# Expert weights of a token tile: eight scalar operations with an accumulated sum in place of three wide ones

**Profiler page.** The page is one execution under the profiler, slowest core; times in us unless marked ns, Lnnn a source line. Parts: engine busy times, 40 slices in busy tenths (PEclk is TensorE's granted clock), DMA queues, the critical chain, the costliest instruction groups (busy, mean ns, idle before and its releaser), DMA issues.

```text
span 724.5 us, 12141 instructions
## 1 busy us (share of the span) xinstructions
PE 463.5 (64%) x3688; PEld 369.2 (51%) x3689; DVE 361.0 (50%) x1016; ACT 261.6 (36%) x483; POOL 294.8 (41%) x364
## 2 busy tenths in 40 slices
PE   3857979987912850254128415987398899658881
PEld 1326466574511640234118315976398788648541
DVE  7880678778811941185118101865154455224464
ACT  6841836755710120041114104753243455223310
POOL 8801201200375057304741770047545422664572
PEclk9785986976965555585658757998589999787995
DMA  7498495770291056159112223554255455433322
GB/s 173 168 292 224 173 159 208 249 102 15 53 210 43 2 94 181 58 145 291 65 36 92 82 82 94 177 161 143 73 170 182 158 186 177 130 110 118 110 66 62
DMA packets 107996, 96.20 MB, mean 133 GB/s; under 512 B 34482, under 2 KB 82866, under 8 KB 107954
## 3 DMA queue, kind: packets, MB, share of 16 engines
q1 hardware_dynamic: 94290, 61.95, 32.5%
q0 software_dynamic: 12800, 33.57, 13.8%
q10 hardware_dynamic: 864, 0.14, 0.1%
HBM read 44.25 MB, written 51.38 MB: 132 GB/s over the span
## 4 chain that ended last, share of the span: by engine, by line
PE 36%; another core or an unknown queue 25%; DVE 17%; issue 10%; ACT 5%; DMA 5%; SPq 2%; ACTq 0%; DVEq 0%
PE bank L644 10%; PE bank L664 7%; PE bank L1764 3%; PE bank L655 3%; PE bank L625 3%; DMA kbd<-k_strips 2%; PE bank L1744 1%; DVE x L541 1%; PE bank L1748 1%; ACT amp L451 1%; PE bank L1752 1%; PE bank L1749 1%; PE bank L1751 1%; DVE amp L1148 1%
## 5 line engine op out<-in xcount | busy, mean ns | idle before, releaser
L97 POOL DMA_INDIRECT slot_rows<-xn,rows x128 | 124.0, 969 | 168.1 <-DVE rows L1296 130.3
L425 POOL DMA_INDIRECT vbd<-slot_rows,rows x128 | 124.9, 976 | 150.1 <-DVE x L541 69.0
L644 PE MATMUL bank<-wall,amp 128*128 x512 | 100.4, 345 | 53.2 <-DVE sh_hid L510 49.2
L644 PEld LDWEIGHTS bank<-wall,amp 128*128 128x128 f32 x512 | 86.5, 211 | 58.3 <-issue 57.8
L510 DVE TENSOR_TENSOR sh_hid<-ex,bank 128x176 f32<-128x176 f32 x128 | 40.8, 335 | 147.0 <-ACT ex L445 116.1
L664 PE MATMUL bank<-wall,amp 88*128 x512 | 76.1, 296 | 28.0 <-ACT qs L457 18.9
L664 PEld LDWEIGHTS bank<-wall,amp 88*128 88x128 f32 x512 | 68.8, 209 | 33.2 <-issue 32.9
L445 ACT ACTIVATE ex<-bank 128x176 f32<-128x176 f32 x128 | 38.5, 320 | 87.1 <-PE bank L644 43.1
L436 ACT ACTIVATE amp<-bank 128x512 f32<-128x512 f32 x64 | 38.1, 596 | 68.1 <-issue 24.2
L655 PE MATMUL bank<-ident,sh_hid 128*88 128x128 f32 x256 | 42.4, 293 | 27.7 <-ACT amp L451 16.6
L1764 PE MATMUL bank<-qs,kbd 128*32 128x16 f32 x1024 | 47.7, 250 | 12.2 <-DMA kbd<-k_strips 8.9
(11 more groups left out here) (275 smaller groups left out, 722.1 us busy)
## 6 DMA issues: line engine op xcount, KB each, us to landing
slot_rows<-pos POOLq DMA_DIRECT2D x32, 512.0 KB, 5.9
kbd<-slot_rows SPq DMA_DIRECT2D x64, 256.0 KB
slot_rows<-qs SPq DMA_DIRECT2D x64, 256.0 KB
wall<-in_wpack SPq DMA_DIRECT2D x22, 256.0 KB
q_strips<-wall SPq DMA_DIRECT2D x16, 256.0 KB
qs<-q_strips SPq DMA_DIRECT2D x16, 256.0 KB
k_strips<-wall SPq DMA_DIRECT2D x8, 256.0 KB
kbd<-k_strips SPq DMA_DIRECT2D x16, 128.0 KB
```

The lines of the kernel that those rows point to most:

```text
L97: g.indirect_dma_start(out=slots_d[m // 2][:, :], out_offset=at_k, in_=xn2[:, i, :], in_offset=None)\
L425: nc.gpsimd.indirect_dma_start(out=back[:, m % BACK, :], out_offset=None, in_=slots_d[q // 2][:, :], in_offset=at_k).then_inc(back_in[m % ...
L644: ins = t.matmul(bank[bk + n // 2][:, n % 2 * 2 * NI:(n % 2 + 1) * 2 * NI], slot_xT[:, r4 % 2, n * P:(n + 1) * P], up_cols[:, :, bass.ds(a ...
```

**Timings so far.**

- median of 3 runs: 725.07 us (722.28 to 730.65)
- profiled execution: 726.25 us
- its span: 724.5 us
- instructions: 12141
- TensorE matmul busy: 463.5 us (64%)
- VectorE busy: 361.0 us (50%)
- ScalarE busy: 261.6 us (36%)
- GpSimd busy: 294.8 us (41%)
- mean granted TensorE clock: 0.77 of full speed

**Task.**

```python
topk_w = topk_w / (jnp.sum(topk_w, axis=-1, keepdims=True) + 1e-20)
topk_w = topk_w * ROUTED_SCALE
rw = jnp.zeros((T, E), dtype=scores.dtype).at[jnp.arange(T)[:, None], topk_idx].add(topk_w)
...
expert_out = jax.vmap(lambda gw_, uw_, dw_: _mlp(x, gw_, uw_, dw_))(Wg, Wu, Wd)
routed = jnp.einsum('eth,te->th', expert_out, rw)
```

**Patch.** In the loop of steps 10 to 25, each of the three operations on a [128, 8, 64] tile (compare, multiply, reduce) gives way to a part of eight `scalar_tensor_tensor` operations on [128, 64], one for each rank. Each compares with a scalar of its own per token, multiplies by the share and writes the sum over the 64 experts. Ranks 0 to 3 are issued after the first half of a group's gated rows, ranks 4 to 7 after the second. The semaphore between the three wide operations goes, and each narrow one counts on `wk_ready`.

```diff
-            def hidden(s, r2):
+            def hidden(s, r2, pairs=(0, 1)):
                 bk = up_bank(s) if isinstance(s, int) else 2 + 2 * r2
-                for b in range(2):
+                for b in pairs:
                     dve.wait_ge(gate_ready, 2 * s + b + 1)
...
-            def weights_of(q, i):
+            def weights_of(q, i, ranks):
                 n = q * S + i
-                mine, slots = pos[:, bass.ds(n, 1), :], pos8[:, bass.ds(n, 1), :].rearrange("p a k -> p (a k)")
-                share = rw[:, bass.ds(n, 1), :]
-                dve.wait_ge(wk_ready, n + 1)
-                v.tensor_tensor(match, mine.to_broadcast([P, 8, NE]), slots.unsqueeze(2).to_broadcast([P, 8, NE]),
-                                ALU.is_equal).then_inc(match_ready, 1)
-                dve.wait_ge(match_ready, 2 * n + 1)
-                v.tensor_tensor(match, match, share.to_broadcast([P, 8, NE]), ALU.mult).then_inc(match_ready, 1)
-                dve.wait_ge(match_ready, 2 * n + 2)
+                mine, slots, share = (a[:, bass.ds(n, 1), :].rearrange("p a k -> p (a k)") for a in (pos, pos8, rw))
                 to = wk_rows[:, bass.ds(q, 1), i, :].rearrange("p a k -> p (a k)")
-                v.tensor_reduce(to, match, AX.X, ALU.add).then_inc(wk_ready, 1)
+                if ranks[0] == 0:
+                    dve.wait_ge(wk_ready, 8 * n + 1)
+                for k in ranks:
+                    v.scalar_tensor_tensor(out=match[:, k, :], in0=mine, scalar=slots[:, k:k + 1], in1=share,
+                                           op0=ALU.is_equal, op1=ALU.mult, accum_out=to[:, k:k + 1]).then_inc(wk_ready, 1)
...
                     for k in range(STEPS):
-                        hidden(q * STEPS + WEIGHTS_FROM + k, (WEIGHTS_FROM + k) % 2)
-                        weights_of(q, k)
-                dve.wait_ge(wk_ready, TILES + 1)
+                        for b in range(2):
+                            hidden(q * STEPS + WEIGHTS_FROM + k, (WEIGHTS_FROM + k) % 2, (b,))
+                            weights_of(q, k, range(4 * b, 4 * b + 4))
+                dve.wait_ge(wk_ready, 8 * TILES + 1)
```

More of the change, by code:

```diff
@@ L354, in attention @@
                              "hidT_ready", "down_ps", "slot_y_ready"))
-        match_ready, wk_ready, added, groups_stored, stored = (
-            sem(n) for n in ("match_ready", "wk_ready", "added", "groups_stored", "stored"))
+        wk_ready, added, groups_stored, stored = (
+            sem(n) for n in ("wk_ready", "added", "groups_stored", "stored"))
         PAIRS = S * 8
```

**Estimate beforehand.** The prediction took TensorE's 2.96 us step as the bound, with freed VectorE time worth 0; late second halves added +1.6 to +4 us, partly swallowed by stalls, so about +1 us: 726 us, range 719 to 734.

**Outcome.** Slower: a run takes 0.90% more time than it did.

The changed kernel takes 733.01 us (median of 29 runs, 728.21 to 740.39); the kernel before takes 726.35 us in the 29 runs beside it. The ratio is 1.0090, with a 95% interval of 1.0065 to 1.0115: 0.9% slower, 6.7 us. The profiled execution of the changed kernel took 729.36 us and is thus one of its shorter ones.

A forecast was written before the change was run, and what follows sets the result against it.

The forecast's parts named there:

- a change of less than 1%: Whole kernel: the time stays within 1% of the kernel before, chance 0.66; faster by over 1% 0.14, slower 0.20.
- late second half: Weights' steps: second gated half waits behind four operations, 0.8 to 1.0 us; after two to five stalls, about +1 us.
- The price of a narrow operation: VectorE in the weights' steps: 0.19 to 0.26 us per 64-element operation, 1.5 to 2.1 us a step.
- Freed VectorE time is worth nothing: Weights' steps: up to 0.5 us of VectorE time freed a step, off TensorE's 2.96 us path, gains nothing.
- The rival in which eight operations at 0.345 us each make VectorE's step 3.34 us: Weights' steps: 0.38 us over TensorE's for 16 steps, +6 us, 734 us with late halves; slower by over 1%: 0.20.
- which end on an unknown queue and which no VectorE work feeds: Chain's long waits, such as 6.20 us at 514.17: taken as independent of VectorE's work.

**Why the prediction was right and where it failed.**

The measured 733.01 us is 0.9%, 6.7 us, above the 726.35 us beside it. The forecast was 726 us, 1 us above the kernel before, within a range of 719 to 734 us, and with a change of less than 1% as the likeliest case. Both the range and that case held, and both near their edge: the interval of the ratio (1.0065 to 1.0115) reaches over 1%. Slower was the right way, but the size was about a seventh of what was measured, and it was to come from the late second half of the gated rows, which is not the main cause. So it is partly luck that the time lies in the range.

- **The price of a narrow operation: right.** The forecast put the pitch at 0.19 to 0.26 us, from the add-back's rows. It was 0.21 us, read from four starts in a row, and the eight of a step took 1.65 us in place of 2.07 us. The Trainium skill, VectorE: DVE Perf Modes, section "Two Vector instructions with no wait between them", says that an operation that also writes out its accumulator is two instructions. The trace agrees, with 128 reads of 0.08 us for 128 operations; they lie inside the pitch.
- **Freed VectorE time is worth nothing: right.** The steady step stayed at 2.96 us. With all the weights' operations taken out, the kernel took 1.0047 of the time before, so it gained nothing. The forecast added up busy times, 2.65 us; from start to start VectorE's step took 2.74 us where nothing held it (477.02 to 479.76 us in the kernel before), since a wide operation starts 0.8 us after the last. That still fits in 2.96 us.
- **The rival in which eight operations at 0.345 us each make VectorE's step 3.34 us: didn't occur.** The time came close to its 734 us, but by another way: the operations followed each other at 0.21 us, and groups 10 to 16 of the pipeline, the six steps without a gather, took 17.70 us, 17.72 us before.
- **The late second half: small.** The forecast gave it 0.8 us at each of two to five steps after a stall, about +1 us in the end. With the eight operations moved behind both halves the kernel still took 1.0069 (1.0027 to 1.0110) of the time before, and with the three wide operations kept but the compare moved between the halves 1.0001 (0.9960 to 1.0042). The two profiles with narrow operations and the new order need 0.6 and 1.9 us more from group 10 to 28 than their partners in the old order (87.46 against 86.82, 89.81 against 87.96), the size of the forecast, but the ratios of those kernels don't resolve it.
- **The step that failed: "which end on an unknown queue and which no VectorE work feeds".** The forecast took the long waits in the chain as given. They are waits for TensorE's counts on its semaphores, which come late while GpSimd's gathers run, and they grew when VectorE issued eight narrow operations a step in place of three wide ones: from group 24 to 28 the pipeline took 35.15 us in place of 29.70 us.

The main cause is that VectorE issues eight narrow operations a step in the loop in place of three wide ones; the loss needs neither their work, nor their order, counts or sums. With the weights' work left out and eight operations of a single column in its place, lasting 1.13 us a step, the kernel took 1.0152 (1.0091 to 1.0213) of the time before. With no operation at all in that place it took 1.0047 (1.0008 to 1.0087). These intervals miss each other by only 0.0004, and the two kernels ran on different chips, each beside its own runs of the kernel before; the stage tells them apart better. From group 10 to 28 the first needed 88.08 us and the second 82.68 us, the kernel before 82.47 us and the changed one 89.81 us. In each of the seven kernels with eight narrow operations a step the stage takes 86.8 us or more, in each of the four with at most three wide ones 82.7 us or less; on average they are 5.8 us apart, most of the measured 6.7 us.

How it comes to an end on the path is seen in the trace: in the second run of 16 gathers, the last one before the first add-back, two counts of TensorE get through late in it in place of four (ScalarE's copy of group 22's rows starts at 514.12 us before and at 524.18 us after, where the gathers end 0.6 us apart). More of the pipeline is then left to do at the lower clock (0.50 to 0.52 of 2.4 GHz in both kernels), and the next gather starts 13.28 us after the start of the last one of the run in place of 9.37 us. In all seven kernels with eight narrow operations that copy comes 2.6 to 3.1 us after the end of the gathers, in the other four 2.7 to 14.1 us before it.

Left open: whether it is the number of the operations or their kind, as every kernel with the loss issues `scalar_tensor_tensor` in the loop and no other does; and by which path they hold back TensorE's counts. Running at the same time can't be all of it. The count of the transposes done by 505.1 us was held until 518.38 us, and for the last 7 us of that VectorE issued nothing; it was idle for 14.14 us before this operation:

```profile
525.50 0.34 DVE L510 TENSOR_TENSOR sh_hid<-ex,bank 128x176 f32<-128x176 f32 x1 [14.14 <-ACT ex L445]
```

The instruction fetches in the profile's page are equal in number (23 packets of queue 8 and 19 of queue 14 in both kernels), so more fetching isn't it. A share of the loss may also be the absence of the wide operations with two inputs in SBUF, which draw out a gather that starts during them from 0.95 to as much as 1.44 us: with the wide multiply alone the kernel took 0.9946 (0.9905 to 0.9988), with nothing 1.0047. But pauses of 0.33 us on GpSimd between the gathers of the changed kernel (ratio 1.0061, 1.0010 to 1.0111) left the stage at 89.23 us, and the stage without any wide operation was as short as before. And two ratios are more than their stages explain: the 1.0152 of the one-column kernel (5.6 of 11 us), and the 1.0047 of the kernel without weights, whose stage is 0.2 us longer than before.

**What to carry to other kernels.**

Fewer busy microseconds on an engine off the path can still make a kernel slower: when a few wide operations are cut into many narrow ones, price more than their busy time (here eight operations of one column lengthened the stage as much as eight of 64), above all where another engine's indirect gathers run at the same time. A wait "on an unknown queue" that recurs in a chain is worth opening before it is called unrelated: compare when the producer ended (505.1 us here) with when the consumer went on (518.40 us). And when single executions are noisy in other stages, lay a fixed pair of marks around the changed stage; here that told 82 from 88 us in every profile, where a ratio had an interval of 0.4% on each side.

**What the runs showed of the hardware.**

- While GpSimd's gathers ran back to back (one every 1.26 us), in the changed kernel TensorE's semaphore counts reached the other engines 13 us and more after the matmuls' ends (transposes done by 505.1 us, count at 518.38 us), one by one, and the rest arrived within 0.4 us of each other, some 3 us after the last gather's issue ended (521.1 and 524.1 us). A count of VectorE in the same stretch was not held (its operation ended at 510.55 us, the count was there at 510.56 us).
- A gather of 0.95 us that started while VectorE ran a wide operation with two inputs in SBUF was drawn out to as much as 1.44 us. In the kernel before, in the one with the wide operations in split order and in the one with the multiply alone, twelve gathers took over 1.1 us, and each had started during a compare or a multiply and ended 0.82 to 0.87 us after it. Gathers that started during the reduce, with one input, kept 0.95 to 0.98 us. Narrow operations of 64 columns drew a gather out to 1.05 us at most.
- VectorE's `scalar_tensor_tensor` takes 0.28 us alone and 0.21 us in a row at 64 columns, and eight in a row take 1.66 us at 64 columns and 1.13 us at one, so 63 of the 64 columns cost 0.53 us for all eight.
